# A factorisation tower: five blocks of ten on ACT, an accumulating DMA in the join, contraction in 64-row parts

**Profiler page.** How to read it: one execution, slowest core, us unless ns; L and a number is a source line. 1 busy time by engine, 2 the same in 40 slices (tenths; PEclk the granted TensorE clock), 3 DMA queues, 4 the chain that set the end, 5 groups by cost and what they waited for, 6 DMA issues and landing times.

```text
span 1346.8 us, 21658 instructions
## 1 busy us (share of the span) xinstructions
PE 1247.0 (93%) x5752; PEld 985.7 (73%) x5752; DVE 1180.9 (88%) x3489; ACT 862.3 (64%) x2765; POOL 1059.0 (79%) x958
## 2 busy tenths in 40 slices
PE   0079999999999999999999999999999999999997
PEld 0057777787778877787777877788777877788776
DVE  1269999988999899988999889998999889998981
ACT  1137776657766687657676577666876577665772
POOL 7758878888888878888888888888788887655562
PEclk9989999999999999999999999999999999999998
DMA  7752422213222242212422232222422132211000
GB/s 219 171 116 69 91 78 63 72 56 76 58 65 69 62 94 70 68 42 56 95 72 64 57 76 73 52 67 62 99 69 64 47 62 82 72 60 60 7 1 1
DMA packets 146064, 95.54 MB, mean 71 GB/s; under 512 B 110720, under 2 KB 119478, under 8 KB 145510
## 3 DMA queue, kind: packets, MB, share of 16 engines
q1 hardware_dynamic: 134788, 89.01, 23.8%
q0 software_dynamic: 9984, 2.58, 2.8%
q10 hardware_dynamic: 1168, 2.56, 0.5%
HBM read 86.43 MB, written 10.79 MB: 72 GB/s over the span
## 4 chain that ended last, share of the span: by engine, by line
DVE 36%; PE 33%; issue 13%; POOL 11%; ACT 3%; SPq 2%; DMA 1%; DVEq 0%; POOLq 0%; ACTq 0%
DVE scaled_y L625 27%; PE p_y L927 7%; PE p_y L928 7%; PE p_y L929 7%; POOL emb L466 6%; PE p_top L839 5%; DVE prod L570 4%; DVE prod_low L582 4%; ACT scaled_y L699 2%; PE p_cross L828 1%; POOL scaled_y L484 1%; POOL scaled_y L480 1%; ACT x_diag L708 1%; POOL scaled_y L476 1%; PE p_x L908 1%
## 5 line engine op out<-in xcount | busy, mean ns | idle before, releaser
L625 DVE SCALAR_TENSOR_TENSOR scaled_y<-p_y,x0R,scaled_y 128x128 f32<-128x128 f32 x2944 | 803.1, 339 | 72.1 <-PE p_y L929 55.1
L699 ACT ACTIVATE scaled_y<-p_y,x0R 128x128 f32<-128x128 f32 x2048 | 582.6, 377 | 172.2 <-PE p_y L929 163.1
L927 PE MATMUL p_y<-w_high,x_high 128*128 128x512 f32 (+1 forms) x1280 | 551.8, 431 | 21.4 <-DVE scaled_y L625 16.0
L929 PE MATMUL p_y<-w_high,x_low 128*128 128x512 f32 (+1 forms) x1280 | 499.6, 390 | 0.0
L928 PE MATMUL p_y<-w_low,x_high 128*128 128x512 f32 (+1 forms) x1280 | 499.3, 390 | 0.0
L466 POOL DMA_INDIRECT emb<-in_tbl,ids_sb x273 | 287.3, 1052 | 78.2 <-issue 67.9
L927 PEld LDWEIGHTS p_y<-w_high,x_high 128*128 128x128 f32 x1280 | 241.6, 189 | 131.1 <-DVE scaled_y L625 72.5
L677 ACT ACTIVATE prod_high<-prod 128x512 fp32r<-128x512 f32 (+2 forms) x224 | 143.2, 639 | 238.7 <-DVE prod L570 233.1
L929 PEld LDWEIGHTS p_y<-w_high,x_low 128*128 128x128 f32 x1280 | 241.1, 188 | 51.8
L928 PEld LDWEIGHTS p_y<-w_low,x_high 128*128 128x128 f32 x1280 | 243.0, 190 | 44.8
L484 POOL TENSOR_TENSOR scaled_y<-scaled_y 128x512 f32<-128x512 f32 x128 | 192.8, 1506 | 40.7 <-DVE scaled_y L625 27.4
(11 more groups left out here) (58 smaller groups left out, 770.6 us busy)
## 6 DMA issues: line engine op xcount, KB each, us to landing
pair_b<-x_twice SPq DMA_DIRECT2D x32, 702.0 KB
pair_b<-x_twice SPq DMA_DIRECT2D x32, 468.0 KB
pair_a<-x_twice SPq DMA_DIRECT2D x32, 234.0 KB
pair_b<-x_twice SPq DMA_DIRECT2D x32, 234.0 KB
x_twice<-emb SPq DMA_DIRECT2D x64, 78.0 KB, 3.8
emb<-in_tbl,ids_sb POOLq DMA_INDIRECT x273
pair_b<-x_twice SPq DMA_DIRECT2D x32, 88.0 KB
x_rows<-emb_df ACTq DMA_DIRECT2D x8, 312.0 KB, 3.8
```

Source lines behind the costliest of these rows:

```text
L625: dve.scalar_tensor_tensor(total, p_y[k % YBANKS][:, i * P:(i + 1) * P], x0R[:, UG * g + u, f:f + 1], total, ALU.mult, ALU.add).then_inc(s ...
L699: last = act.activation(scaled_y[:, n % RING, a, i, :], p_y[k % YBANKS][:, i * P:(i + 1) * P], ACT.Copy, scale=x0R[:, UG * g + u, BF * b + ...
L927: pe.matmul(bank, x1_high[:, g % 2, columns], high, start=True, stop=False)
L929: pe.matmul(bank, x1_low[:, g % 2, columns], high, start=False, stop=True).then_inc(y_ready, 1)
```

**Timings so far.**

- time, median of 3: 1348.24 us (1347.85 to 1348.69)
- profiled execution: 1348.6 us, span 1346.8 us
- TensorE (PE) matmuls: 1247.0 us busy, 93%
- VectorE (DVE): 1180.9 us, 88%
- GpSimd (POOL): 1059.0 us, 79%
- ScalarE (ACT): 862.3 us, 64%
- ACT's scalings (L699): 2048, 582.6 us busy
- idle before the weight loads of layer 2's first matmul: 131.1 us, 72.5 of it ended by DVE's sums
- POOL's first three joins, mean: 1326, 1447, 1506 ns
- mean of all DMA: 71 GB/s

**Task.**

```python
x0 = e; xk = e
for W in (f0, f1, f2):
    z = jnp.einsum('bfd,bgd->bfgd', x0, xk).reshape(b, f * g, d)
    cur = jnp.einsum('bpd,pm->bmd', z, W)
    outs.append(cur); xk = cur
z = jnp.sum(jnp.concatenate(outs, axis=1), axis=-1)
h = relu(concat([z, dense_ctx]) @ W_top1 + b_top1)
y = relu(h @ W_top2 + b_top2) @ W_top3
```

**Change tried.** ACT scales blocks 0, 2, 4, 6 and 8; DVE sums the 19 fields of the other five. POOL starts an accumulating DMA that adds the fourth and fifth of ACT's blocks to the second and third (128 partitions x 1024 numbers, 512 KB), issues its gathers, and then joins with four additions instead of five. The contraction takes half the rows at a time: rows 0 to 63 hold samples 0 to 3 and rows 64 to 127 samples 4 to 7, so `x0_diag` has 4 x 40 columns instead of 8 x 40, and each unit has two matmuls of 64 rows in place of one of 128. All four units of a group are contracted in one go, at block 38 of the next group, into the banks of `p_cross`, `p_x1` and `p_top`.

```diff
-    BY_ACT = (0, 3, 5, 7)
+    BY_ACT = (0, 2, 4, 6, 8)
-    JOINS = 5
+    JOINS = 4
-    CONTRACT_AT = ((2, 8, 14, 20), (56, 62, 68, 74), (82, 88, 94, 100), (122, 128, 134, 140))
+    CONTRACT_AT = 38
-    L3_AT = tuple(26 + 2 * i for i in range(-(-F // L3_FIELDS)))
-    TOP1_AT, TOP2_AT, TOP3_AT = (50, 51, 53, 54), (61, 63), 70
+    L3_AT = tuple(42 + i for i in range(-(-F // L3_FIELDS)))
+    TOP1_AT, TOP2_AT, TOP3_AT = (56, 57, 59, 60), (65, 67), 72
-    DIAG_AT = ((22, 25, 28, 31), (75, 76, 77, 79), (101, 102, 104, 105), (142, 144, 147, 149))
+    DIAG_AT = (6, 12, 18, 24)
-        own_sample = sb("own_sample", [P, J])
+        own_sample = sb("own_sample", [P, JH])
-        x0_diag = sb("x0_diag", [P, UG, J, FB])
+        x0_diag = sb("x0_diag", [P, UG, JH, FB])
...
+            def add(c, g, u):
+                n = unit(c, g, u)
+                blocks = scaled_y[:, n % RING]
+                pool.wait_ge(scaled, ACTS * (n + 1))
+                pool.dma_start(blocks[:, 1:3].rearrange("p a b n -> p (a b n)"),
+                               blocks[:, 3:5].rearrange("p a b n -> p (a b n)"),
+                               accum_op=ALU.add).then_inc(added[n % 2], 16)
             def join(c, g, u):
-                pool.wait_ge(scaled, ACTS * n + 3)
+                pool.wait_ge(added[n % 2], 16 * (n // 2 + 1))
                 pool.tensor_tensor(blocks[:, 1], blocks[:, 1], blocks[:, 2], ALU.add).then_inc(joined, 1)
-                pool.wait_ge(scaled, ACTS * n + 4)
-                pool.wait_ge(joined, JOINS * n + 1)
-                pool.tensor_tensor(blocks[:, 1], blocks[:, 1], blocks[:, 3], ALU.add).then_inc(joined, 1)
                 pool.wait_ge(summed, SUMS * (n + 1))
...
                 for i in range(U):
-                    join(c, i // UG, i % UG)
+                    add(c, i // UG, i % UG)
...
                         gather(of, range(min(done, F), min(done + PER_UNIT, F)))
+                    join(c, i // UG, i % UG)
...
-            def contract(c, g, units):
-                for u in units:
...
-                    pe.matmul(p_cross[:, 0:J * FB], x2T[:, g % 2, u, :],
-                              x0_diag[:, u, :, :].rearrange("p j f -> p (j f)"),
-                              start=True, stop=True).then_inc(cross_summed, 1)
+            def contract(c, g, l1_of):
+                pe.wait_ge(diag_ready, JH * (group(c, g) + 1))
+                pe.wait_ge(joined, JOINS * (unit(c, g, UG - 1) + 1))
+                pe.wait_ge(top_evac, top_use(c, 0))
+                pe.wait_ge(parts_ready, l1_of)
+                wait(pe, cross_ready, CROSS_OUTS * group(c, g))
+                for u, halves in enumerate((((p_cross, 0), (p_top, 0)), ((p_cross, 1), (p_x1, 0)),
+                                            ((p_cross, 2), (p_x1, 1)), ((p_top, 1), (p_x1, 2)))):
+                    for half, (bank, at) in enumerate(halves):
+                        if bank is p_top and half == 0:
+                            pe.wait_ge(top_half_summed, group(c, g) + 1)
+                        rows = slice(PH * half, PH * (half + 1))
+                        last = pe.matmul(bank[:, JH * FB * at:JH * FB * (at + 1)], x2T[rows, g % 2, u, :],
+                                         x0_diag[rows, u, :, :].rearrange("p j f -> p (j f)"),
+                                         start=True, stop=True)
```

More of the change, by code:

```diff
@@ L74, in build_cin_tower @@
     U = P // J
+    JH, PH = J // 2, P // 2
     UG = U // GRP
@@ L96, in build_cin_tower @@
     LAG, COPY_LAG = 1, 1
-    CONTRACT_AT = ((2, 8, 14, 20), (56, 62, 68, 74), (82, 88, 94, 100), (122, 128, 134, 140))
+    CONTRACT_AT = 38
     X0R_COPY_AT = 84
     HALVES = 2
+    CROSS_OUTS = 4
     L3_FIELDS = 4
-    L3_AT = tuple(26 + 2 * i for i in range(-(-F // L3_FIELDS)))
-    TOP1_AT, TOP2_AT, TOP3_AT = (50, 51, 53, 54), (61, 63), 70
-    DIAG_AT = ((22, 25, 28, 31), (75, 76, 77, 79), (101, 102, 104, 105), (142, 144, 147, 149))
+    L3_AT = tuple(42 + i for i in range(-(-F // L3_FIELDS)))
+    TOP1_AT, TOP2_AT, TOP3_AT = (56, 57, 59, 60), (65, 67), 72
+    DIAG_AT = (6, 12, 18, 24)
     GATHERS_FROM = 10
@@ L212, in build_cin_tower @@
         summed = sem("summed")
+        added = [sem(f"added_{i}") for i in range(2)]
         joined = sem("joined")
@@ L220, in build_cin_tower @@
         cross_summed = sem("cross_summed")
+        top_half_summed = sem("top_half_summed")
         cross_ready = sem("cross_ready")
@@ L391, in load_x0R @@
                 sums, scales, diags = (0, 0, 0) if first else (
-                    each * done for each in (SUMS * UG, ACTS * UG, J))
+                    each * done for each in (SUMS * UG, ACTS * UG, JH))
                 base = c * (P * D * F) + h * (U // HALVES * J * D * F)
@@ L473, in join @@
                 blocks = scaled_y[:, n % RING]
-                pool.wait_ge(scaled, ACTS * n + 3)
+                pool.wait_ge(added[n % 2], 16 * (n // 2 + 1))
                 pool.tensor_tensor(blocks[:, 1], blocks[:, 1], blocks[:, 2], ALU.add).then_inc(joined, 1)
-                pool.wait_ge(scaled, ACTS * n + 4)
+                pool.wait_ge(summed, SUMS * (n + 1))
                 pool.wait_ge(joined, JOINS * n + 1)
-                pool.tensor_tensor(blocks[:, 1], blocks[:, 1], blocks[:, 3], ALU.add).then_inc(joined, 1)
-                pool.wait_ge(summed, SUMS * (n + 1))
+                pool.tensor_tensor(blocks[:, 1], blocks[:, 1], blocks[:, 0], ALU.add).then_inc(joined, 1)
                 pool.wait_ge(joined, JOINS * n + 2)
-                pool.tensor_tensor(blocks[:, 1], blocks[:, 1], blocks[:, 0], ALU.add).then_inc(joined, 1)
+                pool.tensor_tensor(blocks[:, 1, 0:2], blocks[:, 1, 0:2], blocks[:, 1, 2:4], ALU.add).then_inc(joined, 1)
                 pool.wait_ge(joined, JOINS * n + 3)
[L486 to L492, removed]
+                wait(pool, cross_summed, group(c, g) - 1)
                 pool.tensor_tensor(x2T[:, g % 2, u, :], blocks[:, 1, 0, :], blocks[:, 1, 1, :],
@@ L512, in body @@
                     if there:
+                        if i == GATHERS_FROM:
+                            gather_waits(of)
                         gather(of, range(min(done, F), min(done + PER_UNIT, F)))
+                    join(c, i // UG, i % UG)
             chunks(pool, body, None)
@@ L524, in _ @@
             dve.wait_ge(ident_ready, 2)
-            dve.reduce_sum(own_sample[:], ident[:].rearrange("p (j d) -> p j d", d=D), AX.X).then_inc(setup_done, 1)
+            dve.reduce_sum(own_sample[:], ident[:].rearrange("p (h j d) -> p j h d", j=JH, d=D), AX.XY).then_inc(setup_done, 1)
             dve.reduce_sum(own_shift[:], ident[:, 0:R1].rearrange("p (f k) -> p k f", k=KK),
@@ L701, in scale_block, with diag, cross_out @@
                 last.then_inc(scaled, 1)
[L703 to L711, removed]
-                for u in units:
[L715 to L719, removed]
+            def diag(c, g, j):
+                act.activation(x0_diag[:, :, j, :], x0R[:, UG * g:UG * (g + 1), :], ACT.Copy,
+                               scale=own_sample[:, j:j + 1]).then_inc(diag_ready, 1)
+            def cross_out(c, g):
+                act.wait_ge(cross_summed, group(c, g) + 1)
+                at = J * UG * g
+                to = cross[:, :, at:at + J * UG].rearrange("p f (u h j) -> p h f u j", h=2, j=JH)
+                from_cross, from_x1, from_top = (bank[:, 0:n * JH * FB].rearrange("p (u j f) -> p f u j", u=n, f=FB)
+                                                 for bank, n in ((p_cross, 3), (p_x1, 3), (p_top, 2)))
+                act.activation(to[:, 0, :, 0:3], from_cross, ACT.Copy).then_inc(cross_ready, 1)
+                act.activation(to[:, 1, :, 1:4], from_x1, ACT.Copy).then_inc(cross_ready, 1)
+                act.activation(to[:, 1, :, 0:1], from_top[:, :, 0:1], ACT.Copy).then_inc(cross_ready, 1)
+                act.activation(to[:, 0, :, 3:4], from_top[:, :, 1:2], ACT.Copy).then_inc(cross_ready, 1)
             def r3_out(c):
@@ L746, in evacuate @@
                 for k in range(GRP):
-                    if t in CONTRACT_AT[k] and (k or not first):
-                        cross_out(*before(c, k), (CONTRACT_AT[k].index(t),))
+                    if t == GB * k + CONTRACT_AT and (k or not first):
+                        cross_out(*before(c, k))
                 if not first:
@@ L800, in body @@
                         rows_out(c, t - COPY_LAG)
-                        if t in DIAG_AT[g]:
-                            diag(c, g, DIAG_AT[g].index(t))
+                        if k in DIAG_AT and (c or g):
+                            diag(*before(c, g), DIAG_AT.index(k))
                 if not (c == 0):
@@ L807, in end @@
             def end():
-                cross_out(LASTC, GRP - 1, range(UG))
+                for j in range(JH):
+                    diag(LASTC, GRP - 1, j)
+                cross_out(LASTC, GRP - 1)
                 r3_out(LASTC)
@@ L817, in _ @@
         def _(pe):
```

(18 more changed lines are left out.)

**After the run.** The kernel now needs 6.7% more time.

The changed kernel takes 1438.16 us (median of 4 runs, 1433.66 to 1441.23) against 1348.05 us: a ratio of 1.0668, 95% interval 1.0653 to 1.0684. It is 90 us slower. The time is near the 1430 us that the prediction gave for its strongest way to the other side, and far from its 1310 us.

What follows compares the result with a forecast made beforehand. POOL was taken as slowest: 1.2 + 3.6 + 4.6 = 9.4 us per unit, expected 9.4 to 9.5. Saving 0.25 us over 128 units is 32 us, less a few for the longer end: 1310 us predicted, range 1250 to 1385.

Steps and rivals of the forecast that it cites:

- strongest way to the other side: Adding transfer takes about 5 us after issue, POOL's cycle becomes 10.4 us, kernel near 1430 us; slower in all 0.26.
- POOL's cycle: POOL per unit: 1.2 + 3.6 + 4.6 = 9.4 us while the transfer lands within the gathers, making POOL the slowest engine.
- The issue and the joins: On POOL per unit: 1.2 us for issuing the adding transfer, about 4.6 us for four joins with their gaps.
- The three gathers: On POOL, between the transfer's issue and the wait for it: some 3.6 us per unit.
- the wait behind them: POOL's wait for 512 KB to be added, after three gathers: no time while the transfer lands within the gathers.
- The prediction's own rows: POOL before: 10.15 us for a unit with three gathers, against a mean of 9.7 us; one join is 1.45 us.
- the longer end: End of the last group, after the steady part: gets longer and gives back a few of the 32 us gained.
- TensorE's saving: In the contraction: about 0.27 us per unit saved if the two 64-row parts run side by side, otherwise nothing.
- DVE's relief: In DVE's sums: four multiply-adds fewer at 0.27 us each, 1.1 us per unit, leaving DVE no longer close to the limit.

**Why the prediction was wrong.**

**The main cause: the new join made POOL's order of work longer, and POOL with its transfer became the slowest path.** The join part alone (ACT five blocks, DVE 19 fields, the adding transfer) takes 1426.5 us where the kernel before takes 1347.7; the contraction part alone takes 1380.2, both together 1438.2. So of 90 us, 58 come with the join part and are not there without it. POOL's four joins have 4.25 us in the mean (1320 + 1446 + 905 + 582 ns) where the five of before had 5.71 (1326 + 1447 + 1506 + 886 + 542 ns). The issue of the transfer, 0.93 us and the 0.3 us behind it, takes nearly all of that back. On top POOL waits for the landing, 248 us over 128 units or 1.9 us per unit. POOL and this transfer make 68% of the chain of work that ended last.

**The step that failed: POOL's cycle was put at 9.4 us per unit, and as a mean over all units.** The prediction added 1.2 us for the issue, 3.6 for three gathers and 4.6 for four joins, and let the transfer land behind the gathers. The cycle measured 10.4 us, 167.0 us over the 16 units of a chunk. The issue and the joins came out (1.3 and 4.5 us). Two terms were mis-sized. The three gathers took 4.1 us in the mean, 3.6 to 4.8, with gaps of 0.3 us between them. And the wait behind them was put at nothing. It was 0.4 us in the mean of the units with gathers, most of it in the second unit of a chunk (2.8 to 5.4 us); but 45 of the 128 units have no gathers (5 in the first chunk, 3 in each of the next five, 9 in the seventh, all 16 in the last), and there POOL waits 3.7 us or more, up to 9.1 us where the pair loads share the DMA engines, 4.8 us in the mean.

The prediction's own rows pointed the other way: 10.15 us, less one join of 1.45, plus an issue of 1.2, is 9.9 us, more than the 9.7 us that it took as the mean of before. Nor does its sum give its forecast, since 32 us off 1348 leaves 1316 us before the longer end is added, not 1310. Its strongest way to the other side (the transfer takes 5 us, the cycle 10.4 us, the time 1430 us) had the wait for the landing and nearly the number. In part that was luck: it added the wait to the sum for a unit with gathers, where little of it is, and had no cost for the contraction, which adds 12 us.

**The mean hid that units without gathers had been POOL's reserve.** Before, POOL took 10.3 us in the mean of the units with gathers, more than the mean of 9.7 us, fell behind, and made it up in units without, which took 8.5 us in the mean and as little as 5.5. After, units with gathers still take 10.3 us, but those without wait for the transfer and take 10.2 us in the mean, 8.5 or more. Compare one group with three gathers a unit to the same group in the next chunk, without: 36.6 and 36.8 us before, 41.2 and 39.7 after. When each unit was joined one unit later, so that no time was spent on the landing, it was 40.9 and 34.1. With either of the two the group took about 40 us; only without both did the relief of DVE and TensorE show.

**Removing the wait alone was not enough, and what holds the kernel then is not shown.** The kernel after, joined one unit later, takes 1405.4 us, 33 less; the join part alone, joined one unit later, 1407.2 us, 19 less than without that. So the wait itself is shown to cost 19 to 33 us. With it gone POOL makes 4 and 7% of the chain and waits 226 and 237 us for ACT's scalings, and TensorE and DVE make 80 and 69%. DVE's layer 1 took back most of what its sums had saved: its products and subtractions take 330.3 us before, 345.9 in the changed kernel, and 419.5 and 459.5 us in these two, where the sums had become 138 us shorter. A single subtraction takes up to 3.4 us beside POOL's issue and join, where this shape took 0.91 us in the mean before. The Trainium skill says in "SBUF — State Buffer", section "Who interferes with whom", that a DVE instruction with two SBUF inputs contends with a GpSimd instruction that reads SBUF; the trace agrees, with a subtraction of 3.26 us beside a join of POOL. TensorE's granted clock, 1.00 before, is 0.96 in the stretches where this happens. How the 57 and 59 us that remain above the kernel before divide between POOL's full units, these longer operations, the clock and, in the first, the contraction was not tried.

**A deeper ring of buffers did not help.** ACT waits 170 us for POOL's joins in the page, which looks like too small a ring. With four units instead of three the kernel takes 1454.2 us, 16 more; the wait fell to 113 us, and a new one for the gathered rows came up. And with three units, but each joined one unit later, ACT waits 1.6 us for POOL's joins and the kernel is still 57 us slower than before. A deeper ring together with the later join was not tried.

**TensorE's saving was nearly right in size and stood in the wrong place.** Two 64-row halves do run side by side: four units take 1.29 us, about 0.3 us each for some 0.5 us before, so 0.2 us is saved where the prediction had 0.27. The Trainium skill states in "TensorEngine Tiling (Array Packing)", section "Key Properties", that different tiles can execute matmuls in parallel; the trace agrees, the halves start 0.01 to 0.04 us apart. What the prediction left out is that a contraction in one go at block 38 forces layer 3 to lie behind it, all ten parts in one stretch of four units instead of five in each of two. In that stretch TensorE was already busy in 44.50 of 44.50 us, and it became 48.1 us with the contraction part alone. Moving layer 3, the MLP and the four contractions among them so, with all else as before, costs the kernel before 14 us (1362.4 us). The contraction part alone costs 32 us; the rest probably goes with the engines' meeting at block 38, where TensorE waits for DVE's reduction and ACT for TensorE, but that was not taken alone.

**DVE's relief was right and worth nothing here.** Its sums fell from 803.1 to 666.5 us, and its idle time before them rose by 180 us.

**What to carry to other kernels.**

An engine whose program waits for a transfer pays the landing in full unless something else stands in its order meanwhile. Here an addition of 1.45 us was moved to a transfer that takes 0.93 us to issue and 5.0 us to land, which was a loss for POOL, since it issues and waits. Size such a move for the units with the least work around it, not for the mean. Before batching or moving work, look at the busy time stretch by stretch: where TensorE was busy all 44.50 us of a stretch, five more parts of layer 3 made it 48.0 us, whatever its mean over the span, and the stretch they had left gave back only 1.1 us.

**What the runs showed of the hardware.**

- An adding transfer of 512 KB from SBUF to SBUF lands 4.5 us after its issue starts with nothing beside it, 5.0 us in the median, and up to 10.2 us; one that shared the DMA engines with the pair loads took 9.9. The Trainium skill's fit in "DMA: Bandwidth & Descriptors", section "Anatomy of one DMA — SWDGE (gpsimd) path", 2.0 us plus bytes / 436e3, would give an estimate of 3.2 us for 524,288 bytes; the measured transfer adds to its destination, and the shortest took 1.3 us more.
- Its issue holds POOL 0.93 us in the mean, about as long as that of a gather (1.05 us before).
- A subtraction of two 128x512 tiles on DVE, 0.91 us in the mean before and 2.31 at the longest, took 3.26 us beside POOL's issue and join; POOL's first join, 1.32 us in the mean of the changed kernel, took 1.73 beside it.
- Two 64-row matmuls on the two halves of the rows, into different banks, start 0.01 to 0.04 us apart; eight of them take 1.29 us.
